# A gated cross-attention and feed-forward block: queues reordered, and later probabilities transposed by DMA

**Trace summary.** How to read it: one execution, slowest core, us unless ns; L and a number is a source line. 1 busy time by engine, 2 the same in 40 slices (tenths; PEclk the granted TensorE clock), 3 DMA queues, 4 the chain that set the end, 5 groups by cost and what they waited for, 6 DMA issues and landing times.

```text
span 183.4 us, 3313 instructions
## 1 busy us (share of the span) xinstructions
PE 170.5 (93%) x1118; PEld 115.2 (63%) x1118; DVE 119.7 (65%) x316; ACT 117.8 (64%) x248; POOL 97.0 (53%) x226
## 2 busy tenths in 40 slices
PE   6999757989599999999999999999999998999993
PEld 2689446858485558655855686568654753674472
DVE  2879987575675785677667776678655853574333
ACT  3174464882889867886788768886888328714630
POOL 1045037817447747654677557556755675452560
PEclk9999999999699999999999999999999999999999
DMA  5999999601000025001700071006100710262003
GB/s 193 353 345 382 404 411 417 264 4 57 0 0 0 4 41 132 0 4 26 195 8 4 8 177 44 7 0 151 80 4 0 156 72 0 44 189 114 0 4 114
DMA packets 18624, 20.20 MB, mean 110 GB/s; under 512 B 13360, under 2 KB 14384, under 8 KB 18608
## 3 DMA queue, kind: packets, MB, share of 16 engines
q1 hardware_dynamic: 18160, 19.34, 32.2%
q10 hardware_dynamic: 448, 0.66, 1.0%
HBM read 12.65 MB, written 4.19 MB: 92 GB/s over the span
## 4 chain that ended last, share of the span: by engine, by line
PE 59%; ACT 13%; DVE 10%; issue 8%; POOL 8%; POOLq 0%; DVEq 0%
PE gate_ps L848 16%; PE up_ps L848 16%; PE out_ps L861 14%; PE att_ps L799 4%; DVE h L635 4%; ACT hhi L318 3%; ACT silu L312 3%; PE att_ps L892 3%; PE att_ps L819 3%; POOL hlo L430 2%; ACT xn L293 2%; ACT probs L277 2%; ACT L277 1%; PE att_ps L809 1%; DVE stats L525 1%
## 5 line engine op out<-in xcount | busy, mean ns | idle before, releaser
L430 POOL TENSOR_TENSOR hlo<-h,hhi 128x512 f16<-128x512 f32 (+1 forms) x54 | 58.1, 1079 | 56.2 <-ACT hhi L318 56.1
L635 DVE SCALAR_TENSOR_TENSOR h<-up_ps,silu 128x512 f32<-128x512 f32 (+1 forms) x54 | 34.0, 629 | 33.7 <-ACT silu L312 33.3
L318 ACT CAST hhi<-h 128x512 f16<-128x512 f32 (+1 forms) x54 | 30.8, 570 | 26.9 <-DVE h L635 26.9
L861 PE MATMUL out_ps<-wd_T,hhi 128*128 128x256 f16 x180 | 40.3, 273 | 0.5 <-POOL hlo L430 0.5
L861 PE MATMUL out_ps<-wd_T,hlo 128*128 128x256 f16 x180 | 40.3, 272 | 0.0
L312 ACT ACTIVATE silu<-gate_ps 128x512 f32<-128x512 f32 (+1 forms) x54 | 29.3, 545 | 14.8 <-PE up_ps L848 14.7
L848 PE MATMUL gate_ps<-xhi,wg_T 128*128 128x512 f16 (+1 forms) x108 | 30.1, 360 | 6.2 <-DVE h L635 5.3
L848 PE MATMUL gate_ps<-xlo,wg_T 128*128 128x512 f16 (+1 forms) x108 | 30.4, 361 | 0.2 <-DVE xlo L628 0.2
L848 PE MATMUL up_ps<-xhi,wu_T 128*128 128x512 f16 (+1 forms) x108 | 30.0, 360 | 0.0
L848 PE MATMUL up_ps<-xlo,wu_T 128*128 128x512 f16 (+1 forms) x108 | 29.9, 359 | 0.0
L861 PEld LDWEIGHTS out_ps<-wd_T,hhi 128*128 128x128 f16 x180 | 17.7, 98 | 4.4 <-POOL hlo L430 1.7
(11 more groups left out here) (131 smaller groups left out, 239.8 us busy)
## 6 DMA issues: line engine op xcount, KB each, us to landing
xs<-in_x SPq DMA_DIRECT2D x7, 512.0 KB, 13.4
xT<-in_x_T SPq DMA_DIRECT2D x7, 512.0 KB, 14.2
out_y<-y_sb SPq DMA_DIRECT2D x6, 512.0 KB, 2.9
wg_int<-in_w_gate SPq DMA_DIRECT2D x1, 768.0 KB, 17.8
wu_int<-in_w_up SPq DMA_DIRECT2D x1, 768.0 KB, 19.2
wd_int<-in_w_down SPq DMA_DIRECT2D x1, 768.0 KB, 17.6
xs<-in_x SPq DMA_DIRECT2D x2, 256.0 KB, 4.5
xT<-in_x_T SPq DMA_DIRECT2D x2, 256.0 KB, 6.7
```

Of the source, the lines that this page charges most:

```text
L318: nc.scalar.copy(hhi[:, c, 0:n], h32[:, c, 0:n]).then_inc(hhi_ready, 1)
L430: nc.gpsimd.tensor_tensor(hlo[:, c, 0:n], h32[:, c, 0:n], hhi[:, c, 0:n], ALU.subtract).then_inc(hlo_ready, 1)
L635: v.scalar_tensor_tensor(out=h32[:, c, 0:n], in0=up_ps[c % 2][:, 0:n], scalar=H_SCALE / (LN_SCALE * QUANT), in1=silu[:, c % 2, 0:n], op0=A ...
L861: last = mm(y_bank(k, j)[:, y_cols(k, j)], half[:, c, j * P:(j + 1) * P], wd_T[:, c], start=(c == 0 and n == 0 and first), stop=(c == HC - ...
```

**Starting point.**

- median of 3 runs: 185.24 us (184.91 to 185.46)
- profiled execution, span: 185.27 us, 183.4 us
- TensorE (PE) busy: 170.5 us, 93%
- VectorE, ScalarE, GpSimd busy: 119.7, 117.8, 97.0 us
- TensorE before gate matmuls, ended by h on VectorE (L635): 5.3 us idle in 5 waits, longest 2.0
- DMA transpose of a half of the rows (128 x 1024, 16 bits): median 3.1 us from issue to landing
- ScalarE, copy of transposed probabilities (L284), 128 x 512: 0.58 us

**Computes.**

```python
def reference(x, ctx, g_xattn, g_ffn, W, b, w_gate, w_up, w_down):
    # x: (4, 1024, 256)   ctx: (4, 64, 256)   weights: int32, 768 x 256
    def xattn(ix, other):
        align = einsum('bld,bmd->blm', ix @ W.T + b, other @ W.T + b)
        return einsum('blm,bmd->bld', softmax(align, axis=-1), other)
    def ffn(x):
        h = silu(x @ (w_gate / 127).T) * (x @ (w_up / 127).T)
        return h @ (w_down / 127).T
    x = x + tanh(g_xattn) * xattn(layernorm(x), ctx)
    return x + tanh(g_ffn) * ffn(layernorm(x))
```

**Modification.** From block 4 on VectorE writes the probabilities, scaled by 2048, as a high and a low half of 16 bits; one DMA transpose per block takes the place of four TensorE transposes, and ScalarE copies its result to the 32-bit tile that attention reads. The coefficient of the attention takes the scale out again. From k = 2 on, the attention of block k + 2 stands after gate group 2 instead of 1, the score of block k + 3 after gate group 4 instead of 3, and the queues of ScalarE and VectorE move with them (the high half of the rows after SiLU 4; the row maximum after the low half; first statistics after h 5). In block 0 the score of block 3 stands after gate group 1 in its own bank, GpSimd computes the factors ahead of the low halves 1 to 5 and the split of context 1, and VectorE takes the statistics of block 4 ahead of the split of block 3's probabilities.

```diff
--- before.py
+++ after.py
@@ -23,6 +23,9 @@
 
 BLOCK_TILES = (2, 2, 4, 4, 4, 4, 4, 4, 4)
 MAX_TILES = 4
+
+PROBS_MOVED_FROM = 4
+PROB_SCALE = 2048.0
 
 MOVED_FROM = 3
 BLOCK = MAX_TILES * P
@@ -100,6 +103,8 @@
         neg_max = sb("neg_max", [P, 2, MAX_TILES], F32)
         probs = sb("probs", [P, 2, MAX_TILES, M], F32)
         probs_hl = sb("probs_hl", [P, 2, MAX_TILES, 2, M], F32R)
+        probs16 = sb("probs16", [P, MAX_TILES, 2, M], F16)
+        probs16_T = sb("probs16_T", [2 * M, MAX_TILES, P], F16)
         prob_sum = sb("prob_sum", [P, 2, MAX_TILES], F32)
         prob_rcp = sb("prob_rcp", [P, 2, MAX_TILES], F32)
         attn_coef = sb("attn_coef", [P, 2, MAX_TILES], F32)
@@ -154,6 +159,7 @@
         s_done, s_added, max_ready = sem("s_done"), sem("s_added"), sem("max_ready")
         probs_ready, phi_ready, plo_ready = sem("probs_ready"), sem("phi_ready"), sem("plo_ready")
         rcp_done, acoef_ready = sem("rcp_done"), sem("acoef_ready")
+        probs_moved = sem("probs_moved")
         pt_done, pt_copied = sem("pt_done"), sem("pt_copied")
         pv_done, x1_ready, xn2_ready = sem("pv_done"), sem("x1_ready"), sem("xn2_ready")
         t2_done, xhi_ready, xlo_ready = sem("t2_done"), sem("xhi_ready"), sem("xlo_ready")
@@ -245,10 +251,18 @@
                 sp.dma_start(xlo[:, a % 2].rearrange("p j c t -> p (j c) t"), row_lo[:],
                              transpose=True).then_inc(lo_moved, 16)
 
+            def move_probs(a):
+                sp.wait_ge(plo_ready, a + 1)
+
+                sp.wait_ge(pt_copied, a)
+                sp.dma_start(probs16_T[:], probs16[:].rearrange("p j h m -> p (j h m)"), transpose=True).then_inc(probs_moved, 16)
+
             for k in range(NB - 1):
-                if k + 2 >= MOVED_FROM and k + 2 < NB:
+                if PROBS_MOVED_FROM <= k + 3 < NB:
+                    move_probs(k + 3)
+                store_y(k, 0, BLOCK_TILES[k])
+                if MOVED_FROM <= k + 2 < NB:
                     move_rows(k + 2)
-                store_y(k, 0, BLOCK_TILES[k])
             for j in range(BLOCK_TILES[LAST]):
                 store_y(LAST, j, j + 1)
             wide = weights_are_wide(sp)
@@ -280,6 +294,12 @@
 
             def copy_pt(a, bank=att_ps[1]):
                 n = BLOCK_TILES[a] * P
+                if a >= PROBS_MOVED_FROM:
+                    act.wait_ge(probs_moved, 16 * (a - PROBS_MOVED_FROM + 1))
+
+                    act.wait_ge(pv_done, FIRST[a] // 2)
+                    nc.scalar.copy(probs_T[:], probs16_T[:].rearrange("p j t -> p (j t)")).then_inc(pt_copied, 1)
+                    return
                 act.wait_ge(pt_done, a + 1)
                 nc.scalar.copy(probs_T[:, soft_at(a) * P:soft_at(a) * P + n], bank[:, 0:n]).then_inc(pt_copied, 1)
 
@@ -373,11 +393,14 @@
 
             for k in range(1, NB):
                 next1, next2, next3 = k + 1 < NB, k + 2 < NB, k + 3 < NB
+                late = k + 2 >= PROBS_MOVED_FROM
                 silu_gate(k, 0)
-                if next2:
+                if next2 and not late:
                     copy_pt(k + 2)
                 h_high(k, 0)
                 silu_gate(k, 1)
+                if next2 and late:
+                    copy_pt(k + 2)
                 if next1:
                     normalise(k + 1, 0)
                 h_high(k, 1)
@@ -391,9 +414,9 @@
                 if next1:
                     normalise(k + 1, 3)
                 h_high(k, 3)
+                silu_gate(k, 4)
                 if next1 and k + 1 >= MOVED_FROM:
                     x_high(k + 1)
-                silu_gate(k, 4)
                 h_high(k, 4)
                 silu_gate(k, 5)
                 if k + 1 < MOVED_FROM:
@@ -497,13 +520,12 @@
                 nc.gpsimd.tensor_copy(wd_T[:, g * (HC // 2):(g + 1) * (HC // 2)].rearrange("p c d -> p (c d)"),
                                       wd_low[:, g * HID:(g + 1) * HID]).then_inc(wd16_ready, 1)
             h_low(0, 0)
+            pool_factors(0)
+            for c in range(1, HC):
+                h_low(0, c)
             pool.wait_ge(ctxm_in[2], 16)
             pool.wait_ge(ctxm_in[3], 16)
             split_ctx(1)
-            h_low(0, 1)
-            pool_factors(0)
-            for c in range(2, HC):
-                h_low(0, c)
             pool_factors(1)
             for k in range(1, NB):
                 for c in range(HC):
@@ -584,6 +606,16 @@
             def split_probs(a):
                 h, js = soft_half(a), slice(soft_at(a), soft_at(a) + BLOCK_TILES[a])
                 dve.wait_ge(probs_ready, a + 1)
+                if a >= PROBS_MOVED_FROM:
+
+                    if a > PROBS_MOVED_FROM:
+                        dve.wait_ge(probs_moved, 16 * (a - PROBS_MOVED_FROM))
+                    v.tensor_scalar(probs16[:, :, 0], probs[:, h], PROB_SCALE, None, ALU.mult).then_inc(phi_ready, 1)
+                    dve.wait_ge(phi_ready, a + 1)
+                    v.scalar_tensor_tensor(out=probs16[:, :, 1], in0=probs[:, h], scalar=PROB_SCALE, in1=probs16[:, :, 0],
+                                           op0=ALU.mult, op1=ALU.subtract).then_inc(plo_ready, 1)
+                    v.reciprocal(prob_rcp[:, h, js], prob_sum[:, h, js]).then_inc(rcp_done, 1)
+                    return
                 v.tensor_copy(probs_hl[:, h, js, 0], probs[:, h, js]).then_inc(phi_ready, 1)
                 dve.wait_ge(phi_ready, a + 1)
                 v.tensor_tensor(probs_hl[:, h, js, 1], probs[:, h, js], probs_hl[:, h, js, 0].bitcast(F32),
@@ -593,7 +625,8 @@
             def attention_factor(a):
                 h, js = soft_half(a), slice(soft_at(a), soft_at(a) + BLOCK_TILES[a])
                 dve.wait_ge(rcp_done, a + 1)
-                v.tensor_scalar(attn_coef[:, h, js], prob_rcp[:, h, js], g_tanh[:, 0:1], None, ALU.mult).then_inc(acoef_ready, 1)
+                v.tensor_scalar(attn_coef[:, h, js], prob_rcp[:, h, js], g_tanh[:, 0:1],
+                                1.0 / PROB_SCALE if a >= PROBS_MOVED_FROM else 1.0, ALU.mult, ALU.mult).then_inc(acoef_ready, 1)
 
             def add_attention(a, pair, banks=att_ps):
                 dve.wait_ge(acoef_ready, a + 1)
@@ -705,22 +738,22 @@
             norm_stats2(1, 0)
             split_probs(2)
             h_of(0, 0)
+            h_of(0, 1)
+            norm_stats1(3)
+            h_of(0, 2)
             attention_factor(2)
-            norm_stats1(3)
-            h_of(0, 1)
             add_attention(2, 0)
-            h_of(0, 2)
+            h_of(0, 3)
             add_attention(2, 1)
-            h_of(0, 3)
+            h_of(0, 4)
             norm_stats2(2, 0)
-            h_of(0, 4)
+            h_of(0, 5)
             norm_stats2(2, 1)
             dve.wait_ge(bdot_copied, 2)
-            h_of(0, 5)
-            row_max(3)
+            row_max(3, out_ps[1])
+            norm_stats1(4)
             split_probs(3)
             x_low(1)
-            norm_stats1(4)
             dve.wait_ge(coef_done, 1)
 
             for k in range(1, NB):
@@ -729,30 +762,38 @@
                 add_ffn(k - 1)
                 if next2:
                     attention_factor(k + 2)
+                late = k + 2 >= PROBS_MOVED_FROM
                 h_of(k, 0)
                 h_of(k, 1)
-                if pairs:
+                if pairs and not late:
                     add_attention(k + 2, 0)
                     add_attention(k + 2, 1)
                 if k == LAST:
                     find_wide_weights()
                 h_of(k, 2)
-                if pairs:
+                if pairs and late:
+                    add_attention(k + 2, 0)
+                    add_attention(k + 2, 1)
+                elif pairs:
                     norm_stats2(k + 2, 0)
                 h_of(k, 3)
+                if pairs and late:
+                    norm_stats2(k + 2, 0)
                 if pairs:
                     norm_stats2(k + 2, 1)
-                if next3:
+                if next3 and not late:
                     row_max(k + 3)
                 h_of(k, 4)
                 if next1 and k + 1 >= MOVED_FROM:
                     x_low(k + 1)
-                if next4:
-                    norm_stats1(k + 4, tiles=(0, 1))
+                if next3 and late:
+                    row_max(k + 3)
                 h_of(k, 5)
                 if k + 1 < MOVED_FROM:
                     x_low(k + 1)
-                elif not next1:
+                if next4:
+                    norm_stats1(k + 4, tiles=(0, 1))
+                if not next1:
                     dve.wait_ge(wide_sum, 1)
                     v.tensor_copy(wide_flag[:], att_ps[0][0:1, 0:1]).then_inc(flag_set, 1)
                 if next4:
@@ -929,14 +970,15 @@
             gate_up(0, 0)
             pe.wait_ge(bdot_copied, 2)
             gate_up(0, 1)
+
+            pe.wait_ge(x1_ready, FIRST[2] // 2)
+            score(3, out_ps[1])
             gate_up(0, 2)
             transpose_probs(2)
             gate_up(0, 3)
             attend(2)
```

(15 more changed lines are left out.)

**Effect.** The edit saved 3.4% of the run time.

The changed kernel took 178.98 us (178.89 to 179.28, 4 runs) against 185.32 us in the same comparison: ratio 0.9664, interval 0.9645 to 0.9683. The span fell from 183.4 to 177.2 us. The forecast was 179.8 us.

A forecast was written before the change was run, and what follows sets the result against it. TensorE was taken to bound the kernel where blocks of four tiles run, and to be held up by others in blocks 0 and 1. Sum: 185.2 - 1.9 - 3.5 = 179.8 us, range 177.8 to 182.6.

The forecast's parts named there:

- the step on the score: Block 0: block 3's score fills a 1.6 us hole of TensorE instead of standing ahead of the down products.
- the 3.5 us for blocks 0 and 1: Blocks 0 and 1: gain counted from nearly all 3.1 us idle, part of the clock's fall and block 0's hole.
- 3.1 us idle: TensorE between 36 and 60 us: idle time, nearly all of which was to go.
- this chain, and its 4 to 5 us: Block 2's factors on GpSimd start only after VectorE's statistics; with these moved they should end 4 to 5 us sooner.
- The part of the clock: TensorE's clock falls to 0.96, then 0.88, between 42 and 48 us; part of 1.4 us (0.12 x 12) was to go.
- the 1.9 us counted: Later blocks: five groups of four probability transposes off TensorE, 5 x 0.44 = 2.2 us, less 0.3 for small waits.
- The way to slower: Small DMA lands 1.5 us late in five blocks, ScalarE and TensorE behind it: 7.5 us lost, 187 us; slower 0.08.

**Why the prediction was right, and which of its steps were not.**

The time was right, 179.8 forecast against 178.98 us measured; two of its terms were off and the step on the score was wrong. Part of the agreement is luck: the 3.5 us for blocks 0 and 1 is not a sum, as the parts named for it (3.1 us idle, up to 1.4 us of the clock, a hole of 1.6 us) come to 6.1.

**The main cause is the order of the queues in blocks 0 and 1, and in it one line of VectorE's.** With the DMA transposes and the later places off the kernel took 180.85 us against 185.52 (ratio 0.9757); with blocks 0 and 1 back in their old order and the DMA kept, 183.85 us (0.9903). Before, GpSimd could start block 2's norm factors only when VectorE had taken block 4's statistics, which stood behind a softmax split and a low half. With all the moves the factors ended 4.2 us sooner (41.25 against 45.42 us). With the line of the statistics alone put back behind these two the kernel took 182.10 us (0.9809 against 0.9664 for the whole change), GpSimd again stood idle 2.73 us for them, and block 2 started 2.55 us later. The prediction had this chain, and its 4 to 5 us.

**The gain of blocks 0 and 1 was mis-sized, 3.5 us against 4.34.** It was set by judgement beside idle time, one hole and part of a clock loss. The starts of the blocks say 1.47 us in block 0 and 2.87 in block 1.

**The step on the score was wrong.** The prediction let block 3's score fill a hole of 1.6 us and counted that as gain. With the score alone put back behind the last gate group the kernel took 179.40 us, ratio 0.9660 against 0.9664: its new place is worth nothing that can be measured. The down products behind it wait for GpSimd's low halves, 1.4 us after the change, and the score spent that wait. Block 0's gain comes from another place, a move that neither the description of the change nor the prediction names: VectorE takes h 1 ahead of statistics and h 2 ahead of an addition that waits for attention. Before, TensorE waited three times for h (h and gate groups are numbered from 0):

```profile
25.42 0.38 PE L848 MATMUL gate_ps<-xhi,wg_T 128*128 128x256 f16 x2 [1.61 <-DVE h L635]
27.18 0.38 PE L848 MATMUL gate_ps<-xhi,wg_T 128*128 128x256 f16 x2 [0.30 <-DVE h L635]
30.16 0.38 PE L848 MATMUL gate_ps<-xhi,wg_T 128*128 128x256 f16 x2 [1.00 <-DVE h L635]
```

After the change none of these waits is left. The first is filled by the score; the other two are gone since h 1 and h 2 come sooner:

```profile
25.30 0.38 PE L889 MATMUL gate_ps<-xhi,wg_T 128*128 128x256 f16 x2
...
28.49 0.39 PE L889 MATMUL gate_ps<-xhi,wg_T 128*128 128x256 f16 x2
```

Gate group 2 starts 3.76 us after block 0 both times, gate group 4 then 6.95 us after it instead of 8.50, and that is more than the 1.47 us that block 0 gains in all. No run put this move back alone, so its worth is read from the trace and not shown. GpSimd's order is needed to keep the gain: with its order of before (context split and one low half ahead of the factors) gate group 4 still started at 6.96 us, but block 1 started 1.90 us later than after the change, a fall of TensorE's clock there included, and 0.71 us of it was left at block 2 (179.84 us).

**The part of the clock was real but cost less than was put on it.** Before the change the granted clock fell to its lower level, 0.50 of full or 1.2 GHz, from about 47.5 to 50.9 us, after a wait of 1.96 us. The prediction put up to 1.4 us on it. With the statistics put back, TensorE waited 1.99 us at the same place without a fall in the profiled execution; from the end of the wait to block 2's start it needed 6.48 us (46.32 to 52.80), before the change 6.78 (47.71 to 54.49). The same kernel took 181.82 us with a mean clock of 1.00 and 182.06 to 182.17 us at 0.99. Both say about 0.3 us. The waits show why it is so little: at full clock the down products stand 0.7 us for the low half of h on GpSimd, and at half clock they don't. But with blocks 0 and 1 back in their old order and the DMA kept, a fall of the same length came later, from about 49.3 to 52.7 us, and the same stretch took 7.21 us (47.93 to 55.14), 0.73 more than 6.48. So the price here was 0.3 to 0.7 us, by where the fall lay. These are comparisons between kernels and a few executions; no run held the clock as its only difference. The Trainium skill (TensorE: Matmul & The Clock Gate, section Terms) prices throttled time at about that time times (1 - K/N); by it the 3.4 us at half clock would cost an estimated 1.7 us. These traces show 0.3 to 0.7 us of it on the path.

**The removed transposes were right in mechanism, but brought less than the 1.9 us counted.** One set cost 0.44 us of TensorE where it is the limit (from 94.12 us to the next gate group at 94.56). Blocks 2 to 6 gained 1.74 us in all: blocks 3 to 6 became 0.37, 0.44, 0.42 and 0.55 us shorter, block 2 not at all. With the later places kept and the transposes back on TensorE, blocks 2 to 6 were only 1.33 us longer than after the change (0.02, 0.38, 0.44, 0.43 and 0.06), and the kernel took 180.68 us, ratio 0.9726 against 0.9664, about 1.1 us. The rest of block 6, 0.40 us, and the 0.39 us of block 7 are there in the kernels without the DMA transposes too. Before the change TensorE stood at the end of block 6 for GpSimd's last low half:

```profile
141.35 0.58 ACT L312 ACTIVATE silu<-gate_ps 128x512 f32<-128x512 f32 x1
146.47 0.28 PE L861 MATMUL out_ps<-wd_T,hhi 128*128 128x256 f16 x1 [0.23 <-POOL hlo L430]
```

That SiLU, number 4, stood behind 1.05 us of the rows' high half on ScalarE and started 1.37 us after gate group 5; ahead of it, as in the change, it starts after 0.41 us, and the wait is gone. The move was not undone alone. Against these gains stands the 0.4 us that kernels with the DMA transposes take longer behind the last addition. In block 2 ScalarE is the limit: it leaves the exponentials, loads its table and only then reaches the first SiLU. Its timeline after the change:

```profile
51.10 0.33 ACT L291 ACTIVATE probs<-scores,neg_max 128x64 f32<-128x64 f32 x1
51.55 1.28 ACT L332 ACT_TABLE_LOAD   x1
52.84 0.60 ACT L332 ACTIVATE silu<-gate_ps 128x512 f32<-128x512 f32 x1
```

TensorE's second gate group ends near 53.6 us and it then waits 0.66 us for h, which follows this SiLU. With TensorE's own transposes in place and the early blocks as after the change, block 2 was 19.38 us long at the early places and 19.23 at the later ones; with the DMA 19.21. This limit comes with the earlier start: with blocks 0 and 1 in their old order and the DMA kept, block 2 took 18.76 us against 19.17 before, 0.41 us less; its first SiLU started 2.36 us after the block did, and 2.81 us after the change. The Trainium skill (ScalarE: Activation LUTs, section What ACT_TABLE_LOAD costs) gives 1283 ns for the load and about 1380 ns for a drain beside it. The trace agrees with the load, 1.28 us; the SiLU starts 1.29 us after it, so behind the load no drain is seen here.

**The way to slower did not come.** It was a transfer landing late in each block, with ScalarE and TensorE standing behind it. The probability transposes landed in 2.4 us (3.1 us was assumed, from ones of twice the size), and ScalarE's five copies had 0.0 us of idle time in front of them.

**The later places of attention and score** are not a gain of their own: with them and with TensorE's transposes the kernel took 180.68 us, without them 180.85, the intervals of the ratios overlap, and blocks 3 to 5 are 18.72 to 18.74 us long in both.

What stays open: three of the early moves put back one by one (statistics, GpSimd's order, score) cost 2.55, 0.71 and 0.0 us at block 2's start, 3.26 together; all four at once cost 4.85 (33.34 us from block 0 to block 2 against 28.49). The other 1.6 us holds the fourth move, VectorE's order of h in block 0, and a fall of the clock; they were not told apart.

**What to carry to other kernels.**

Where many queues are tied together, ask of each small group that another engine's long serial chain waits for (here 1.4 us of statistics ahead of 5 us of factors) what stands ahead of it in its queue without being needed sooner; moving that one group was worth more (1.45% of the time) than five matmul groups removed (0.62%). Work moved into a hole pays only if the engine was not going to wait later in the same block, so follow the stretch to the next wait. Size such a change by the starts of the stages, not by adding up idle time and time at a lower clock. When a change is undone piece by piece, see that the pieces make up the whole diff: here VectorE's order of h in block 0, and a SiLU moved ahead of the rows' high half, hid behind the named parts.

**What the hardware showed that was not expected.**

- A wait of 1.96 us was followed by a fall of TensorE's clock to half, and a wait of 1.99 us at the same place in a kernel that differs in blocks 0 and later was not. With GpSimd's old order in block 0 the clock fell to 0.50 from 36 to 39 us, behind a wait of 2.24 us for a low half. Such a fall may come or stay away, and goes with a time some tenths of a us longer: with the score put back, executions at mean clock 1.00 took 179.16 to 179.40 us and those at 0.99 took 179.77 and 179.80 us. In the one of these that was profiled the fall lay at block 0's start, from about 20.7 to 24.1 us.
- A DMA transpose of half the size is not half as long: 2.4 us for 128 x 512 against 3.2 us for 128 x 1024 in the same kernel, both of 16 bits.
